# Scan and feed-forward in one program per engine, with the skip term on TensorE

## What was changed

The feed-forward becomes a set of functions, one or more per engine, that the scan's own per-engine programs call. Its buffers are carved from buffers of the scan that are no longer used (`delta`, `ex` and `u` for the first x, `rep` for the weights, `w_bx` for the rest), its PSUM from the scan's banks. The first x round is placed in the slots before the last scan, the load of the weights after the last `decay`, and the weights' quantizing after the last scan. In the scan, the skip is a matmul with a diagonal matrix that starts the accumulation of `ps_y`, the gate moves from GpSimd to VectorE with two `gated` buffers in place of one, and the (tile 1) `w_bx` items of states 10 and 11 move from ScalarE to GpSimd. The block's barrier between the stages and the second identity matrix are gone.

```diff
@@ setup, VectorE
+                for h in range(CH):
+                    nc.vector.tensor_scalar_mul(d_diag[:, h], ident[:], d_sb[:, h:h + 1]).then_inc(w_ready, 1)
@@ GpSimd
-                def gate(q):
...
-                    nc.gpsimd.tensor_tensor(gated[:]..., yv[:]..., sz[:, q % 4], ALU.mult).then_inc(gated_ok, 1)
@@ spread
-                        w_bx[:, q % 2, 1, :, 12:16, :],
+                        w_bx[:, q % 2, 1, :, 10:16, :],
...
                 for s in range(FIRST, LAST + 8):
+                    if s == -12:
+                        ffn_constants(pool)
+                    if s == ALL - 1:
+                        pool.wait_ge(u_ps, ROUNDS)
+                        ffn_gpsimd(pool, False)
...
+                ffn_gpsimd(pool, True)
@@ ScalarE
-                ITEMS = [(0, n) for n in range(8, DS)] + [(1, n) for n in range(8, 12)]
+                ITEMS = [(0, n) for n in range(8, DS)] + [(1, n) for n in range(8, 10)]
...
-                    for offset, a, b in ((-6, 0, 4), (-5, 4, 7), (-4, 7, 9), (-2, 9, 12)):
+                    for offset, a, b in ((-6, 0, 4), (-5, 4, 6), (-4, 6, 8), (-2, 8, 10)):
...
+                    if s == ALL - 3:
+                        ffn_scalar(act, "first x")
                     if (q := due(s, 22)) is not None:
                         normalize(q)
+                    if s == ALL + 7:
+                        ffn_scalar(act, "head")
+                ffn_scalar(act, "rounds")
@@ VectorE
-                def skip(q):
+                def gate(q):
                     dve.wait_ge(sum_ps, (q + 1) * UNITS)
-                    dve.wait_ge(xc_ok, q + 1)
-                    after(dve, gated_ok, q)
-                    for h in range(CH):
-                        last = nc.vector.scalar_tensor_tensor(yv[:, h], xc[:, q % 4, h], d_sb[:, h:h + 1], ps_y[:, h], ALU.mult, ALU.add)
-                    last.then_inc(yv_ok, 1)
+                    dve.wait_ge(sz_ok, q + 1)
+                    after(dve, out_ps, q - 1)
+                    nc.vector.tensor_tensor(gated[:, q % 2]..., ps_y[:]..., sz[:, q % 4], ALU.mult).then_inc(gated_ok, 1)
...
-                for s in range(FIRST, LAST + 8):
+                for s in range(FIRST, ALL):
...
+                    if s == ALL - 7:
+                        dve.wait_ge(d_saved, 16 * CH * ROUNDS)
+                        dve.wait_ge(u_ok, ROUNDS)
+                        ffn_vector(dve, "first x")
+                    if s == ALL - 3:
+                        ffn_zero_rest(dve)
+                    if s == ALL - 2:
+                        ffn_vector(dve, "first sum")
+                    if s == ALL - 1:
+                        residual(ROUNDS - 2)
...
+                ffn_weights(dve, 0)
+                gate(ROUNDS - 1)
+                ffn_weights(dve, 1)
+                ffn_vector(dve, "second x")
+                residual(ROUNDS - 1)
+                ffn_vector(dve, "second sum")
+                ffn_vector(dve, "rounds")
@@ TensorE
                 def total(g):
...
+                    if g % UNITS == 0:
+                        pe.wait_ge(xc_ok, q + 1)
+                        after(pe, gated_ok, q)
+                    if g % KS == 0:
+                        nc.tensor.matmul(ps_y[:, h], d_diag[:, h], xc[:, q % 4, h], start=True, stop=False)
                     pe.wait_ge(prod_ok, g + 1)
-                    if g % UNITS == 0:
-                        after(pe, yv_ok, q)
...
+                    if s in (ALL - 2, ALL + 3):
+                        output(ROUNDS - 2 if s < ALL else ROUNDS - 1)
...
+                ffn_tensor(pe)
@@ feed-forward, ScalarE "head" (before: x_magic(1), x_turned_out(0), gates)
+            x_turned_out(0, 0)
+            act.wait_ge(w_turned, 1)
+            ... copies of the turned weights
+            gates(0, (0, 1))
+            x_magic(1)
```

More of the change, by code:

```diff
@@ L1346, in activated @@
                     act.wait_ge(conv_ps, q + 1)
-                    after(act, yv_ok, q - 3)
+                    after(act, sum_ps, UNITS * (q - 3) if q > 3 else 0)
                     after(act, u_ok, q - 3)
@@ L1509, in _ @@
                 NORMED = {-9: (0, 1), -8: (2,), -2: (3,), 2: (4,), 3: (5,), 4: (6,), 5: (7,)}
-                for s in range(FIRST, LAST + 8):
+                for s in range(FIRST, ALL):
                     if (q := due(s, 10)) is not None:
-                        skip(q)
+                        gate(q)
                     if 0 <= s < ALL:
@@ L1633, in _ @@
                         small(q)
-                    if (q := due(s, 18)) is not None:
+                    if (q := due(s, 18)) is not None and q < ROUNDS - 2:
                         output(q)
+                    if s in (ALL - 2, ALL + 3):
+                        output(ROUNDS - 2 if s < ALL else ROUNDS - 1)
                     if (q := due(s, -21)) is not None:
@@ L1672, with __init__, __call__, quantizer_buffers @@
 MAGIC = 0.75 * 2.0 ** 23
-def quantizer_buffers(sb, name, blocks, buffers=1):
-    return {
[L1678 to L1682, removed]
+class Carver:
+    def __init__(self, tile):
+        self.tile, self.used = tile, 0
+    def __call__(self, *shape):
+        n = 1
+        for extent in shape:
+            n *= extent
+        piece = self.tile[:, self.used:self.used + n]
+        self.used += n
+        if len(shape) == 2:
+            return piece.rearrange("p (a b) -> p a b", b=shape[1])
+        if len(shape) == 3:
+            return piece.rearrange("p (a b c) -> p a b c", b=shape[1], c=shape[2])
+        return piece
+def quantizer_buffers(get, blocks, buffers=1):
+    return {
+        "amax": get(blocks),
+        "inv": get(blocks),
+        "scale": [get(blocks) for _ in range(buffers)],
+        "xn": [get(blocks * BK) for _ in range(buffers)],
+        "magic": [get(blocks * BK) for _ in range(buffers)],
     }
@@ new lines, in fp4_ffn, with rounds, sync, store @@
+def fp4_ffn(nc, x_all, x_done, ident, small, first, early, late, banks, scanned, decayed, outputs_read, w_gate, w_up, w_down, out):
+    sem = nc.alloc_semaphore
+    ps_g, ps_u, ps_x, ps_t, ps_d = banks
+    limits = small(2, HB_)
+    cst = small(3, QT)
+    magic_col = small(2)
+    qx = {"amax": small(XB_), "inv": small(XB_), "scale": [small(XB_)], "xn": [first[0]], "magic": [first[1]]}
+    x_hat = first[2]
+    w_raw = early(WB * BK)
+    qw = quantizer_buffers(early, WB)
+    x_hatT = early(2, QT * P)
+    guT = early(2, 3 * P)
+    downT = early(3, D)
+    qh = quantizer_buffers(late, HB_, 2)
+    silu = late(2, FI)
+    h = late(QT * FI)
+    h_hat = late(QT, FI)
+    h_hatT = late(3, QT * P)
+    y = late(2, QT, D)
+    stats = late(QT, 6)
+    spare = late(1)
+    mv = late(QT, 2)
+    rstd = late(4, QT)
+    names = ("f_weights_in", "f_consts", "w_zeroed", "w_chain", "w_turned", "wT_ok",
+             "x_chain", "f_pool_x", "x_hat_ok", "x_turned", "xT_ok", "gate_ps", "up_ps", "silu_ok", "h_ok",
+             "h_chain", "x_magic_ok", "h_magic_ok", "h_q", "h_hat_ok", "h_turned", "hT_ok", "down_ps", "f_chain", "f_var_ok",
+             "f_pool", "f_rstd_ok", "y_f_ok", "limits_ok")
+    (weights_in, consts, w_zeroed, w_chain, w_turned, wT_ok,
+     x_chain, pool_x, x_hat_ok, x_turned, xT_ok, gate_ps, up_ps, silu_ok, h_ok,
+     h_chain, x_magic_ok, h_magic_ok, h_q, h_hat_ok, h_turned, hT_ok, down_ps, f_chain, var_ok,
+     pool_f, rstd_ok, y_ok, limits_ok) = (sem(n) for n in names)
+    y_out = [sem(f"y_f_out{par}") for par in range(2)]
+    W_LOADS = 7
+    def rounds(engine, body):
+        for r in range(QROUNDS + 2):
+            body(r, r % 2)
+    exists = lambda r: 0 <= r < QROUNDS
+    def sync(sp):
+        sp.wait_ge(w_zeroed, 2)
+        for m, w in enumerate((w_gate, w_up)):
+            for c, (a, n) in enumerate(FC3):
+                at = (m * 3 + c) * D
+                sp.dma_start(w_raw[0:n, at:at + D], w[a:a + n, :]).then_inc(weights_in, 16)
+        sp.dma_start(w_raw[:, 6 * D:], w_down).then_inc(weights_in, 16)
+        def store(r, par):
+            sp.wait_ge(y_ok, (r + 1) * QT)
+            sp.dma_start(out[bass.ds(r * QT * P, QT * P), :].rearrange("(t p) d -> p t d", p=P), y[:, par]).then_inc(y_out[par], 16)
+        def body(r, par):
+            if exists(r - 2):
+                store(r - 2, par)
+        rounds(sp, body)
+        for stored in y_out:
+            sp.wait_ge(stored, 8 * QROUNDS)
+    def constants(pool):
+        nc.gpsimd.memset(limits[:, 0], 1e-12).then_inc(limits_ok, 1)
+        nc.gpsimd.memset(limits[:, 1], HALF_ULP_DOWN).then_inc(limits_ok, 1)
+        nc.gpsimd.memset(cst[:, 0], EPS).then_inc(consts, 1)
+        nc.gpsimd.memset(cst[:, 1], -0.5).then_inc(consts, 1)
+        nc.gpsimd.memset(cst[:, 2], -1.0).then_inc(consts, 1)
+        nc.gpsimd.memset(magic_col[:, 0:1], MAGIC).then_inc(consts, 1)
+        nc.gpsimd.memset(magic_col[:, 1:2], -MAGIC).then_inc(consts, 1)
+    def zero_rest(dve):
+        dve.wait_ge(*decayed)
+        for m in range(2):
+            a, n = FC3[2]
```

(260 more changed lines are left out.)

366 lines of the change are left out of this document (31 added, 335 removed).

## What the kernel has to compute

```python
# layer 1, scan
xz = x @ W_in.T;  xc, z = jnp.split(xz, 2, axis=-1)          # 256 inner channels
xc = silu(causal_conv(xc, conv_w) + conv_b)
dBC = xc @ W_x.T                                             # 64 delta, 16 B, 16 C
delta = softplus(delta @ W_dt.T + b_dt);  A = -exp(A_log)
deltaA = exp(delta[..., None] * A)                           # 256 channels x 16 states
BX = delta[..., None] * Bm[:, :, None, :] * xc[..., None]
hs = scan of h = deltaA * h + BX over positions
y = einsum('bldn,bln->bld', hs, Cm) + Dp * xc                # Dp * xc is the skip
out = y * silu(z) @ W_out.T                                  # silu(z) is the gate
x = layernorm(x + out)
# layer 1, feed-forward (q: per block of 16, scale = max|.|/6, round to the FP4 grid)
h = silu(q(x) @ q(w_gate).T) * (q(x) @ q(w_up).T)            # 352 wide
x = layernorm(x + q(h) @ q(w_down).T)
```

## Where the time went without the edit

| what | value |
|---|---|
| time, median of 3 runs | 2466.28 us (2464.99 to 2466.90) |
| the profiled execution's own time | 2467.09 us |
| its span in the profile | 2465.4 us |
| busy share of the span: PE, DVE, ACT, POOL | 87%, 82%, 76%, 61% |
| a sequence of the steady scan | about 25.2 us |
| a round of the steady feed-forward | about 16.5 us |
| last scan ends; last `product` of GpSimd ends | 2142.9; 2147.6 us |
| first x round on VectorE: six operations, sum | 2.54 + 0.69 us |
| a scan-stage residual and its statistics on VectorE | about 1.3 us |

### Profiler output for the unedited kernel

How to read it: one execution, slowest core, us unless ns; L and a number is a source line. 1 busy time by engine, 2 the same in 40 slices (tenths; PEclk the granted TensorE clock), 3 DMA queues, 4 the chain that set the end, 5 groups by cost and what they waited for, 6 DMA issues and landing times. The chain is left out here.

```text
span 2465.4 us, 62187 instructions
## 1 busy us (share of the span) xinstructions
PE 2142.1 (87%) x22913; PEld 1460.3 (59%) x22913; DVE 2018.3 (82%) x4720; ACT 1883.0 (76%) x5145; POOL 1511.7 (61%) x1188
## 2 busy tenths in 40 slices
PE   6999999999999999979964888888888887647875
PEld 3666666666666666659953555655555565425554
DVE  4777777777778877757768999999999999779995
ACT  4777777777777777756555999999999999534443
POOL 3344343334443355624466899999999999825553
PEclk9999999999999999989987999999999999768887
DMA  3011100111110011123327788888888888300000
GB/s 94 18 24 24 24 18 22 22 23 22 24 24 15 14 25 28 24 91 95 91 77 167 159 185 186 183 183 184 179 183 186 180 186 185 74 9 18 13 18 22
DMA packets 216944, 203.40 MB, mean 83 GB/s; under 512 B 79649, under 2 KB 145730, under 8 KB 216642
## 3 DMA queue, kind: packets, MB, share of 16 engines
q1 hardware_dynamic: 212546, 191.02, 34.4%
q0 software_dynamic: 4096, 8.40, 1.2%
HBM read 167.38 MB, written 31.98 MB: 81 GB/s over the span
## 5 line engine op out<-in xcount | busy, mean ns | idle before, releaser
L1256 POOL TENSOR_TENSOR hs<-hs,c_rep 128x1024 f32<-128x1024 f32 x256 | 600.9, 2370 | 39.3 <-DVE hs L1466 39.3
L1466 DVE TENSOR_TENSOR_SCAN hs<-decay,ps_bx 128x1024 f32<-128x1024 f32 x256 | 580.8, 2275 | 8.1 <-PE ps_bx L1609 7.2
L518 ACT ACTIVATE probs<-neg_s,neg_max 128x256 f32<-128x256 f32 x1024 | 512.0, 502 | 67.2 <-DVE neg_max L609 66.9
L609 DVE CUSTOM_DVE_ANT_0 neg_s<-clipped,ps_rel 128x256 f32<-128x256 f32 x1024 | 368.9, 416 | 169.0 <-DVE clipped L598 140.1
L1394 ACT ACTIVATE decay<-rep,a_sb 128x255 f32<-128x255 f32 x1024 | 431.6, 498 | 24.8 <-DVE hs L1466 21.3
L526 ACT COPY probsT<-ps_T 128x512 f32<-128x512 f32 x512 | 294.9, 576 | 163.3 <-PE ps_T L771 163.3
L1609 PE MATMUL ps_bx<-ident_s,w_bx 128*128 128x128 f32 x2048 | 279.4, 281 | 129.3 <-DVE hs L1466 61.9
L598 DVE TENSOR_SCALAR clipped<-ps_qk 128x1024 f32<-128x1024 f32 x256 | 312.0, 1219 | 89.1 <-PE ps_qk L747 84.5
L1609 PEld LDWEIGHTS ps_bx<-ident_s,w_bx 128*128 128x128 f32 x2048 | 235.9, 144 | 177.9 <-DVE hs L1466 85.0
L747 PE MATMUL ps_qk<-kT,arena 64*128 64x256 f32 x2048 | 293.2, 405 | 5.5 <-DVE clipped L598 3.5
L758 PE MATMUL ps_rel<-rel_sb,arena 64*32 64x256 f32 x8192 | 281.7, 383 | 5.9 <-POOL arena L422 5.9
(11 more groups left out here) (260 smaller groups left out, 3754.2 us busy)
## 6 DMA issues: line engine op xcount, KB each, us to landing
rep<-d_dram SPq DMA_DIRECT2D x128, 1024.0 KB, 7.6
q_c<-q_dram SPq DMA_DIRECT2D x512, 8.0 KB
d_dram<-delta SPq DMA_DIRECT2D x64, 128.0 KB, 2.8
rows_by_expert<-cum SPq DMA_DIRECT2D x20, 256.0 KB, 2.3
rows<-rows_by_expert SPq DMA_DIRECT2D x20, 256.0 KB
outputs_by_expert<-y_st SPq DMA_DIRECT2D x20, 256.0 KB
arena<-in_moe_packed_w SPq DMA_DIRECT2D x1, 4624.0 KB, 15.1
x_st<-in_attn_x SPq DMA_DIRECT2D x32, 128.0 KB, 2.1
```

The lines of the kernel that those rows point to most:

```text
L518: last = nc.scalar.activation(probs[:, u % 2, n], neg_s[:, u % 2, n], ACT.Exp, scale=-1.0, bias=neg_max[:, u % 2, n:n + 1], accum_out=row_ ...
L609: last = nc.vector.tensor_tensor_reduce(out=neg_s[:, u % 2, n], in0=clipped[:, u % 4, hh, c], in1=ps_rel[:, c, hh], scale=-1.0, scalar=3.0 ...
L1256: nc.gpsimd.tensor_tensor(hs[:, g % HB], hs[:, g % HB], c_rep[:, q % 3].unsqueeze(1).to_broadcast([P, CT, L]), ALU.mult).then_inc(prod_ok, 1)
L1466: nc.vector.tensor_tensor_scan(hs[:, g % HB].rearrange("p j t -> p (j t)"), decay[:, g % 4].rearrange("p j t -> p (j t)"), ps_bx[:, g % 2] ...
```

## On the chip

The edit saved 1.4% of the run time.

The changed kernel took 2429.85 us (2428.92 to 2430.94), beside 2465.64 us (2464.71 to 2466.90) for the kernel before on the same chip: ratio 0.9855, 95% interval 0.9838 to 0.9872, 35.8 us less. The profiled executions' spans are 2427.6 and 2465.4 us, 37.8 us apart.

What follows compares the result with a forecast made beforehand. ScalarE was taken to limit the steady scan, with VectorE taking over after the change. From 2466 us, 11 us (scan) and 18 us (seam, net) were subtracted: 2437 us, 8 in 10 between 2424 and 2450.

Steps and rivals of the forecast that it cites:

- the two gains: Steady scan 11 us over about 27 sequences; seam 23.6 us gone, net 18 us after what the last slots give back.
- ScalarE stops being the limit: Steady scan: VectorE takes over with 24.4 us of work; a sequence takes 24.75 us, 0.4 us less, 11 us in all.
- the two items at 0.498 us each: Steady scan: two of twelve w_bx activations leave ScalarE for each sequence, 1.0 us less work there.
- 0.35 us of waiting: Steady scan: part of VectorE's present 0.6 us of waiting stays, taking a sequence from 24.4 to 24.75 us.
- a net 0.3 us less: Steady scan, GpSimd: loses its 1.28 us gate, takes half as much again of a 1.90 us spread.
- The skip's move to TensorE: Steady scan: TensorE gains four passes, about 1 us a sequence by its busy share, and has room.
- The forecast's way to a slower kernel: TensorE's queue waits on VectorE's gate at every sequence's first total: 48 us lost, 2485 us; slower given 0.04.
- the difference of two skips and a gate: Steady scan, VectorE: two skips of 0.9 us traded for one gate estimated at 0.7 us, 0.2 us less.
- the seam: From last scan's end to feed-forward's first product: 42.6 us falls to about 19 us, 23.6 us gone.
- The 18.1 us from the weights' quantizing to the first product: Seam: this stretch keeps its length, begins when the last scan ends, with a gate of 0.7 us inside.
- 5.5 us are given back in the last slots: Before the last scan's end: first x's operations and sum 3.2 us, one residual 1.3, a late gate perhaps 1.
- The feed-forward's rounds: Feed-forward after the seam: its own rounds, 16.5 us each, keep their work.
- the 29 us that were forecast: Whole kernel: total gain, 11 us from the steady scan and 18 us net from the seam.

## Looking back

### Why the prediction was right in its direction and short in its size

The forecast was 2437 us; measured were 2429.85 us, inside its range of 2424 to 2450 us. Of the two gains one was about half of what came, the other a little too large.

**Main cause.** The kernel is 36 us faster for two reasons that add. With the scan's own changes alone, and the feed-forward still in a block of its own, it took 2443.2 us (before: 2466.2 us), and the joined programs brought it from there to 2429.9 us. The larger part is the steady scan: a sequence fell from 25.27 to 24.47 us, 21.3 us over 27 sequences. What drives that part is the relief of ScalarE by two of its twelve items, the activations by which it fills its share of `w_bx`. With those two given back, and skip and gate left in their new places, ScalarE was busy for 25.18 us of a sequence, a sequence took 25.49 us and the kernel 2456.4 us. The two other moves make the room that the relief needs, on GpSimd and on VectorE, as said below.

**That ScalarE stops being the limit, that VectorE takes over, and that a sequence takes 24.75 us: this step missed, and with it the size (11 us forecast, 21.3 us measured).** ScalarE remained the fullest engine, 248.7 of 250 us busy, as before. Its work fell by 0.80 us and so did the sequence. The forecast had counted the two items at 0.498 us each, 1.0 us. In the trace after, items in a row overlap: four last about 1.7 us and two about 0.9 us (start, busy us), so that one more costs 0.40 us.

```profile
1815.25 1.71 ACT L1394 ACTIVATE w_bx<-uT,b_tok 128x256 f32<-128x256 f32 x4
...
1818.44 0.91 ACT L1394 ACTIVATE w_bx<-uT,b_tok 128x256 f32<-128x256 f32 x2
```

The Trainium skill, "ScalarE: Activation LUTs", section "What ACT_TABLE_LOAD costs", states that back-to-back activations overlap by about 93 ns. The trace agrees, with 0.498 less 0.40 us.

The larger error was VectorE. Its work was put at 24.4 us, near what the trace has (248.2 of 250 us, 24.29 us of a sequence), but 0.35 us of waiting was added on top because it had waited 0.6 us before, and only 0.18 us came. Of the waiting before, in 16 sequences, 3.3 us stood ahead of a scan, for TensorE's `ps_bx`, and 4.3 us ahead of the skip, for TensorE's sum (us in total, times, longest us):

```profile
DVE yv L1474 <- PE ps_ys L1621: 4.3, 15, 0.3
DVE hs L1466 <- PE ps_bx L1609: 3.3, 15, 0.2
```

In the kernel after no such wait is listed in that stretch, and 1.7 us of idle time stand ahead of the gates. How much of this ScalarE's relief brought, and how much the gate's leaving GpSimd, no run separates. The rest of the miss is in the forecast's own readings: it took 25.2 us for the pace before, where the residuals lie 25.27 us apart, and wrote the 0.45 us from 25.2 to 24.75 as 0.4 us. ScalarE and VectorE now stand within 0.1 us of each other.

**That GpSimd gives up its gate and takes half as much again of its spread, a net 0.3 us less: about right (24.2 us of a sequence became 24.0 us), and it mattered more than was said.** With the two items moved to GpSimd in the kernel before, where it still had the gate, it became the limit (246.9 of 250 us) and the kernel took 2473.3 us, 0.28% more than before. So the ScalarE relief is worth nothing unless the gate leaves GpSimd first.

**The skip's move to TensorE, put at about 1 us: its price was right, its use was not seen.** TensorE took 1.2 us more for a sequence. The forecast's way to a slower kernel, that TensorE would wait for VectorE's gate at every sequence's first total, didn't come in the steady scan: the diagonal matmuls that stand behind that gate show no idle time before them from 1550 to 1950 us. But the forecast counted for VectorE only the difference of two skips and a gate, 0.2 us. With the skip put back on VectorE, so that the gate reads two operands from SBUF, the gate took 2.55 us in place of 0.69 us, a sequence 27.02 us and the kernel 2510.2 us. Joined to PSUM's sum, the skip is what makes a gate on VectorE cheap.

**That the seam, from the last scan's end to the feed-forward's first product, falls from 42.6 to 19 us: 22.6 us measured, 20.0 us gained where 23.6 were forecast.** The 18.1 us from the weights' quantizing to the first product were 21.6 us, and 1.0 us stands ahead of them, a residual that had been expected before the last scan. The gate inside was foreseen. Not foreseen were 3.3 us in which VectorE, in its program's order, waited for ScalarE's activation of the second x, which now stands behind the first two gates: with the activation put first, the seam was 19.3 us. A further 1.4 us went into one operation of 128x70 elements that took 1.65 us in place of 0.23 us. Against that, the first x was already quantized and turned before the weights were, and the stretch from the turned weights' input to the first matmul with them fell from 5.6 to 3.7 us.

**That 5.5 us are given back in the last slots: 4.7 us measured** from the 28th residual to the last scan's end. The composition was another: the first x's operations cost 1.9 us more than their own length, as one of 0.19 us took 2.11 us, and the residual expected ahead of the last scan ran behind it. The feed-forward's rounds kept their time, as said (280.4 against 280.0 us).

The errors of size partly cancel. Against the 29 us that were forecast, the two traces' spans lie 37.8 us apart: the scan gave 10.3 us more and the seam 3.6 us less than forecast, the last slots took 0.8 us less, the stretch ahead of the first residual was 1.7 us shorter, and the feed-forward 0.5 us longer. The medians lie 35.8 us apart, as the profiled execution of the kernel before took 2467.1 us, 1.5 us over its median.

### What to carry to other kernels

When an engine is 99% busy, an engine at 98% beside it is not yet known to have waits of its own: the waits it shows may come from the others, and shrink when work is moved. Before giving work to a less busy engine, sum the work of every engine per iteration after the move; here a move from ScalarE to GpSimd lost 0.28% alone and carried the gain once GpSimd had been freed. When two stages are joined, write down the in-order list of each engine at the joint: one pair of operations in the wrong order cost 3.3 us of a seam of 22.6 us.

### What the runs showed of the hardware

In these traces a VectorE operation with two SBUF operands waits for a GpSimd operation that is under way and reads SBUF, and the wait is shown as its own busy time. The first x's 128x32 operation started at 2103.97 us and ended at 2106.08 us, when the GpSimd group that had started at 2099.03 us ended (2106.02 us):

```profile
2099.03 6.99 POOL L1270 TENSOR_TENSOR hs<-hs,c_rep 128x1024 f32<-128x1024 f32 x3 [0.60 <-DVE hs L1484]
```

The same kind of operation later took 0.19 us. The 128x70 one of 1.65 us ended at 2129.66 us, GpSimd's group at 2129.57 us; with no GpSimd work beside it (the scan's changes alone) it took 0.23 us. The gate took 0.69 us when one operand came from PSUM and 2.55 us in the mean when both came from SBUF; with both from SBUF and GpSimd idle it took 0.69 us again. The Trainium skill, "SBUF — State Buffer", section "SBUF: two separate sides", states the rule: VectorE and GpSimd share one pair of SBUF ports as an exclusive lock, which a VectorE operation with two SBUF inputs needs against a GpSimd operation that reads SBUF; whoever comes second waits for the whole instruction. The traces agree. In the steady scan of the changed kernel the scan, the spread, the delta, the gate and the residual's sum all take one operand from PSUM, and VectorE does 24.29 us of work in a sequence of 24.47 us beside a GpSimd at 98%.

TensorE's granted clock can fall inside a scan that is busy on every engine. With two items given back to ScalarE, TensorE waited 2.00 us for them, its granted clock was 0.50 (the level of 1.2 GHz) from 1747 to 1749 us, and four matmuls took 2.07 us in place of 1.13 us. Once, at 1848.9 us, the four took 1.13 us after a wait of the same length, so that the wait alone doesn't tell when the clock falls.
